# Gathering each group of 512 edges once for all node tiles that visit it, in a six-pass graph kernel

### What is the reference?

```python
# passes 0, 1: two attention layers; pass 2: attention with edge features (kind A)
e = leaky_relu(alpha_s[src] + alpha_d[dst])
m = segment_max(e, dst); w = exp(e - m[dst]); z = segment_sum(w, dst)
out = segment_sum(w[:, None] * h[src], dst) / z
# passes 3, 4: gated convolution (kind B)
msg = sigmoid(k[dst] + q[src]) * v[src]
agg = zeros.at[dst].add(msg)
# pass 5: MLP on the edge, maximum per node (kind C)
h = relu(concat([x[dst], x[src] - x[dst]]) @ W1.T + b1)
agg = segment_max(h @ W2.T + b2, dst)
```

### What does the change do?

A group is now gathered once and stays in its slot for all tiles that visit it: 196 fetches per pass for 220 steps. The walk is three rows of integers in SBUF (WALK): the tile of a step, the group of a step, and the last step that visits a group; engines read them into registers. Attention scores are summed per edge in PSUM (AD, written at an address from a register), and weights are kept per edge and not per step. The source indices stand ready as integers (SRCI). SyncE frees slots: for each group it waits until the last step that visits it is done and then raises slot_free for GpSimd; it also tells VectorE that rows landed, and sends the rows gathered ahead to DRAM, which ScalarE did. ScalarE takes over from SyncE the loads of the edge rows (ROWB) and resets. The columns of edge features are joined after the rows have landed. Preparation loads the edges in edge order as well.

```diff
+NGP = -(-SPANS // U) * U
+KEPT = NGP // 2
 # pool_pass
-            def gather(g):
-                if direct(n, g):
-                    ready, val = idx_ready(n, g)
-                    gate(e, "pool", sem(ready), val)
-                    free, val = rows_free(n, g, -U)
-                    gate(e, "pool", sem(free), val)
-                    fetch(g, f"rows_in{g.slot}")
             if KINDS[n] == "A":
-                steps(e, [(0, fetch_ahead)], KEPT)
-                kept_all(e, n)
-            steps(e, [(0, gather)])
+                for a in range(KEPT):
+                    if a >= U:
+                        e.wait_ge(sem(f"kept_out{a % U}"), 16 * (n * FILLS[a % U] + a // U))
+                    fetch(2 * a + 1, a % U, f"ahead_in{a % U}")
+            for p in range(NGP):
+                if KINDS[n] == "A" and p % 2 == 1:
+                    continue
+                if p >= U:
+                    e.wait_ge(sem("slot_free"), n * (NGP - U) + p - U + 1)
+                elif KINDS[n] == "A":
+                    e.wait_ge(sem(f"kept_out{p}"), 16 * (n + 1) * FILLS[p])
+                fetch(p, p % U, f"rows_in{p % U}")
+        def sp_keep(e, n):
+            for a in range(KEPT):
+                e.wait_ge(sem(f"ahead_in{a % U}"), 64 * (n * FILLS[a % U] + a // U + 1))
+                e.dma_start(kept_d[a:a + 1, :, :].rearrange("o p (q w) -> p (o q) w", q=Q),
+                            G[:, a % U, :, 0:WT]).then_inc(sem(f"kept_out{a % U}"), 16)
+        def sp_relay(e, n):
+            if KINDS[n] == "A":
                 kept_all(e, n)
+            for p in range(NGP):
+                if p >= U:
+                    last = e.value_load(WALK[0:1, 4 * P + p - U:4 * P + p - U + 1], min_val=0, max_val=NG - 1)
+                    e.wait_ge(sem(RELEASED[KINDS[n]]), last + (RBASE[n] * NG + 1))
+                    e.sem_inc(sem("slot_free"), 1)
+                if KINDS[n] == "A":
+                    if p % 2 == 1:
+                        e.dma_start(G[:, p % U, :, 0:WT],
+                                    kept_d[p // 2:p // 2 + 1, :, :].rearrange("o p (q w) -> p (o q) w", q=Q))\
+                            .then_inc(sem(f"kept_in{p % U}"), 16)
+                elif p >= 1:
+                    ready, val = rows_in(n, At(p - 1))
+                    e.wait_ge(sem(ready), val)
+                    e.sem_inc(sem("landed"), 1)
 # sp_stream's load of ROWB becomes act_rows, gated on the "act" engine
 # pe_scores
+                span = span_of(e, g)
                     for k in range(3):
-                        mm = e.matmul(cand, OT[:, g.par(2), q * P:(q + 1) * P],
-                                      KS[:, bass.ds(t, 1), k, 0:1].rearrange("p a o -> p (a o)").to_broadcast([P, TILES]),
-                                      start=False, stop=(k == 2))
+                        mm = e.matmul(AD[:, bass.ds(span * Q + q, 1)], OT[:, g.par(2), q * P:(q + 1) * P],
+                                      KS[:, bass.ds(t, 1), k, 0:1].rearrange("p a o -> p (a o)"),
+                                      start=False, stop=True, skip_group_check=True)
 # dve_segments
+            v(e.tensor_tensor(s, s, AD[:, 0:VP], ALU.add))
 # pe_pick, kind A
+                    p = span_of(e, g)
+                    gate(e, "pe", sem("rows_joined"), p + (n * NGP + 1))
 # act_pass, kind A
                 def join(g):
-                    gate(e, "act", sem("picked"), grp(n, g, a=-U))
+                    ready, val = rows_in(n, g)
+                    gate(e, "act", sem(ready), val)
-                steps(e, [(0, act_indices(e, n)), (1, join), (1, fields)])
+                steps(e, [(0, join)], NGP)
 # dve_pass
                 def weigh(g):
+                    p = span_of(e, g)
                     gate(e, "dve", sem("picked"), grp(n, g, a=-2))
-                    gate(e, "dve", sem("group_fields"), grp(COPIED[n], g))
-                    one_hots(e, g, lambda q: GF[:, g.par(2), 0, q:q + 1], weighted=True)
+                    one_hots(e, g, lambda q: FLD[:, F_DREL, bass.ds(g.times(Q, q), 1)],
+                             weight=lambda q: FLD[:, F_W, bass.ds(p * Q + q, 1)])
             def pre(g):
-                ready, val = rows_in(n, g)
-                gate(e, "dve", sem(ready), val)
+                p = span_of(e, g)
+                gate(e, "dve", sem("landed"), p + ((n - 3) * NGP + 1))
 # the scalar engine's program
                 if KINDS[n] == "A":
-                    act_ahead(e, n)
+                    steps(e, [(0, act_rows(e, n))], after_head=(lambda: act_moments(e)) if n == 2 else None)
                     act_segments(e, n)
```

More of the change, by code:

```diff
@@ L38 @@
 NG = -(-(SPANS + TILES - 1) // U) * U
-KEPT = NG // 2
+NGP = -(-SPANS // U) * U
+KEPT = NGP // 2
 VB = -(-NG * Q // P)
 VP = VB * P
-REC = 6 * P
-NF = 11
-F_SRC, F_DREL, F_EREL, F_A0, F_A1, F_M, F_XW, F_SHI, F_W, F_SLO, F_S = range(NF)
+REC = 3 * P
+NF = 10
+F_DREL, F_EREL, F_A0, F_A1, F_M, F_SHI, F_W, F_SLO, F_XW, F_S = range(NF)
+V_DREL, V_EREL, V_A0, V_A1, V_SRC, V_SHI, V_W, V_SLO, V_PAD = range(9)
+NV_ = 9
 WT = D + 1
@@ L148, in build @@
         tv_d = nc.dram_tensor("tv_d", [VB, P], i32)
+        walk_d = nc.dram_tensor("walk_d", [6, P], i32)
         kept_d = nc.dram_tensor("kept_d", [KEPT, P, Q * WT], f32)
@@ L187, in build @@
         FLD = sb("FLD", [P, NF, VP])
-        TVR = sb("TVR", [1, VP], i32)
+        WALK = sb("WALK", [1, 6 * P], i32)
+        SRCI = sb("SRCI", [P, VP], u32)
         AS = sb("AS", [P, TILES])
@@ L226, in build @@
         PADR = tmp("PADR", [1, REC + 1], i32)
-        REC_S = flat(FLD)[:, 0:VB * REC].bitcast(i32).rearrange("p (v r) -> p v r", r=REC)
-        VF = tmp("VF", [P, NF - 1, VB, P])
+        WSK = tmp("WSK", [P, 32])
+        VTG = tmp("VTG", [P, 32])
+        VG_I = tmp("VG_I", [P, 2], i32)
+        VG = tmp("VG", [P, 2])
+        CMPG = tmp("CMPG", [P, 2, TILES - 1])
+        WK = tmp("WK", [P, 3, 2])
+        WKI = tmp("WKI", [P, 3, 2], i32)
+        cut = lambda a, r: flat(FLD)[:, a:a + VB * r].rearrange("p (v r) -> p v r", r=r)
+        REC_V = cut(0, REC).bitcast(i32)
+        REC_P = cut(VB * REC, REC).bitcast(i32)
+        SRC_P = cut(2 * VB * REC, P).bitcast(i32)
+        ATT_P = cut(2 * VB * REC + VP, 2 * P)
+        VF = tmp("VF", [P, NV_, VB, P])
         prep.close()
-        IDX = sb("IDX", [P, U, Q], u32)
         G = sb("G", [P, U, Q, 128])
@@ L250, in build @@
         HT = sb("HT", [D, 2, Q * P])
-        B = [pb(f"bank{k}", [P, 512]) for k in range(8)]
+        B = [pb(f"bank{k}", [P, 512]) for k in range(2)]
+        AD = pb("spread_dst", [P, 1024])
+        B += [AD[:, 0:512], AD[:, 512:1024]] + [pb(f"bank{k}", [P, 512]) for k in range(4, 8)]
         block = ctx.enter_context(nc.Block())
@@ L277, in build, with pgrp, fills @@
         PREP = [None, None, None, 0, 1, 2]
[L279 to L285, removed]
-        def rows_in(n, g):
[L289 to L294, removed]
+        RELEASED = {"A": "picked", "B": "msg_ready", "C": "pre_ready"}
+        RBASE = [0, 1, 2, 0, 1, 2]
+        def pgrp(n, g, per=1, a=0):
+            return g.times(per, n * NGP * per + per + a * per)
+        def fills(n, slot):
+            return (n if slot % 2 == 0 else max(0, n - 3)) * (NGP // U)
+        def rows_in(n, g):
+            if KINDS[n] == "A" and g.c % 2 == 1:
+                return f"kept_in{g.slot}", g.rounds(16, n * (NGP // U) * 16 + 16)
+            return f"rows_in{g.slot}", g.rounds(64, fills(n, g.slot) * 64 + 64)
         FILLS = [-(-(KEPT - s) // U) for s in range(U)]
-        def ahead(n, g, per, a=0):
-            return g.rounds(per, n * FILLS[g.slot] * per + per + a * per)
         def kept_all(e, n):
@@ L308, in pool_pass, with fetch @@
             e.wait_ge(sem("table_written"), 16 * TABLE_PARTS * (n + 1))
-            def fetch(g, done):
+            def fetch(p, slot, done):
                 for q in range(Q):
                     e.indirect_dma_start(
-                        out=G[:, g.slot, q, 0:w], out_offset=None, in_=tabs[n][:, :],
-                        in_offset=bass.IndirectOffsetOnAxis(ap=IDX[:, g.slot, q:q + 1], axis=0),
+                        out=G[:, slot, q, 0:w], out_offset=None, in_=tabs[n][:, :],
+                        in_offset=bass.IndirectOffsetOnAxis(ap=SRCI[:, p * Q + q:p * Q + q + 1], axis=0),
@@ L330, in pool_pass @@
-            if KINDS[n] == "A":
-                steps(e, [(0, fetch_ahead)], KEPT)
-                kept_all(e, n)
-            steps(e, [(0, gather)])
[L335 to L353, removed]
@@ L355, in sp_kept @@
-        def sp_kept(e, n):
-            kept_all(e, n)
[L359 to L369, removed]
+            if KINDS[n] == "A":
+                for a in range(KEPT):
+                    if a >= U:
+                        e.wait_ge(sem(f"kept_out{a % U}"), 16 * (n * FILLS[a % U] + a // U))
+                    fetch(2 * a + 1, a % U, f"ahead_in{a % U}")
@@ new lines, in sp_relay @@
+        def sp_relay(e, n):
+            if KINDS[n] == "A":
```

(165 more changed lines are left out.)

71 lines of the change are left out of this document (13 added, 58 removed).

### What did one profiled run look like?

One profiled execution on the slowest core, in us unless ns is written; L12 is line 12 of the kernel. 1 busy time (PEld: TensorE's weight loads), 2 busy tenths in 40 slices (PEclk: granted clock), 3 DMA queues, 4 the chain that ended last, 5 costly groups with the idle time before them and its releaser, 6 DMA issues. The chain is left out here.

```text
span 7323.1 us, 178292 instructions
## 1 busy us (share of the span) xinstructions
PE 4499.6 (61%) x39928; PEld 3648.7 (50%) x39929; DVE 4147.7 (57%) x13344; ACT 1033.3 (14%) x4045; POOL 5186.3 (71%) x5298
## 2 busy tenths in 40 slices
PE   3551677555177655437755555555555555999998
PEld 2441666444166634336654555544555443555554
DVE  7982555798155556435564444444444445777777
ACT  0000122000022100012211111111111111333332
POOL 3777677677677667767757777775777775777775
PEclk7555555555555555555555555555555555555555
DMA  4885222588323259833223333322333332332222
GB/s 104 170 167 80 47 52 52 123 168 164 46 52 52 47 120 188 153 46 53 52 54 78 77 78 78 77 69 72 78 78 78 77 77 52 65 65 65 65 65 51
DMA packets 848742, 610.38 MB, mean 83 GB/s; under 512 B 487176, under 2 KB 763504, under 8 KB 848687
## 3 DMA queue, kind: packets, MB, share of 16 engines
q1 hardware_dynamic: 498350, 328.23, 20.2%
q0 software_dynamic: 169520, 235.13, 17.3%
q10 hardware_dynamic: 180817, 46.36, 2.9%
HBM read 557.22 MB, written 54.42 MB: 84 GB/s over the span
## 5 line engine op out<-in xcount | busy, mean ns | idle before, releaser
L312 POOL DMA_INDIRECT G<-tab_d,IDX x5280 | 5178.0, 981 | 2052.5 <-issue 1411.4
L603 PE MATMUL bank<-G,OEF 128*128 128x68 f32 x5280 | 1204.8, 423 | 472.2 <-DMA G<-tab_d,IDX 451.8
L603 PEld LDWEIGHTS bank<-G,OEF 128*128 128x128 f32 x5280 | 1150.3, 330 | 527.1 <-issue 526.9
L603 PE MATMUL bank<-MSG,OEF 128*128 128x64 f32 x3520 | 853.8, 424 | 679.2 <-DVE MSG L759 675.0
L603 PEld LDWEIGHTS bank<-MSG,OEF 128*128 128x128 f32 x3520 | 783.4, 327 | 737.3 <-issue 717.6
L727 DVE TENSOR_SCALAR OEF<-iotab,GF 128x128 f32<-128x128 bf16 (+1 forms) x3520 | 929.5, 341 | 194.9 <-issue 104.2
L751 DVE TENSOR_TENSOR PR<-bank,G 128x256 f32<-128x256 f32 x660 | 280.5, 425 | 1171.2 <-DMA G<-tab_d,IDX 1160.6
L417 PE MATMUL bank<-ATB,OT 128*128 128x25 bf16 x7920 | 523.1, 182 | 664.1 <-DVE OT L394 548.4
L587 PE MATMUL bank<-KS,OT 128*128 x7920 | 620.5, 240 | 343.5 <-DVE PR L751 284.8
L720 DVE TENSOR_TENSOR ACC<-ACC,bank 128x68 f32 (+1 forms) x1320 | 287.7, 218 | 901.2 <-PE bank L603 639.3
L417 PEld LDWEIGHTS bank<-ATB,OT 128*128 128x128 bf16 x7920 | 428.4, 105 | 713.2 <-issue 663.0
(11 more groups left out here) (288 smaller groups left out, 3742.3 us busy)
## 6 DMA issues: line engine op xcount, KB each, us to landing
ROWB<-rows_d SPq DMA_DIRECT2D x660, 256.0 KB
G<-tab_d,IDX POOLq DMA_INDIRECT x5280
ROWB<-rows_d SPq DMA_DIRECT2D x660, 128.0 KB
kept_d<-G ACTq DMA_DIRECT2D x330, 130.0 KB
G<-kept_d SPq DMA_DIRECT2D x330, 130.0 KB
OHC<-rows_d SPq DMA_DIRECT2D x220, 64.0 KB
tab_d<-TB SPq DMA_DIRECT2D x4, 512.0 KB, 3.2
tab_d<-TB SPq DMA_DIRECT2D x6, 227.5 KB, 4.2
```

Source lines behind the costliest of these rows:

```text
L312: e.indirect_dma_start(out=G[:, g.slot, q, 0:w], out_offset=None, in_=tabs[n][:, :], in_offset=bass.IndirectOffsetOnAxis(ap=IDX[:, g.slot, ...
L603: mm = e.matmul(B[5 + g.par(2)][:, 0:w], OEF[:, g.par(2), q * P:(q + 1) * P], src(g, q), start=(q == 0), stop=(q == Q - 1))
```

### How fast was the old version?

| | before |
|---|---|
| time, median of 3 runs | 7313.92 us |
| span of the profiled execution | 7323.1 us |
| GpSimd (POOL) busy | 5186.3 us, 71% |
| TensorE (PE) busy | 4499.6 us, 61% |
| VectorE (DVE) busy | 4147.7 us, 57% |
| ScalarE (ACT) busy | 1033.3 us, 14% |
| DMA traffic | 610.38 MB, mean 83 GB/s |

### What was expected?

The prediction took GpSimd's gathers to set the pace of most of the kernel. It summed 7314 - 355 (attention) - 230 (gated) - 25 (last pass) + 10 (preparation) = 6714 us, 8 times in 10 between 6560 and 6880 us.

### Faster or slower?

Slower: a run takes 2.6% more time than it did.

The changed kernel takes 7499.98 us (median of 4 runs, 7492.23 to 7503.14) against 7312.74 us before (median of 4 runs): 1.0255 times as long, 95% interval 1.0243 to 1.0268. Slower by 187 us, where 600 us less was forecast.

The account below looks back on a forecast made before the run.

Parts of the forecast that it names:

- GpSimd's gathers set the pace, and 24 fewer per pass save 120 us: Most of the kernel: 196 gather groups per pass instead of 220, at 5.0 us each, if nothing else becomes the limit.
- the two gated passes: Gated passes: expected to follow GpSimd, since PE and VectorE had room; 2 x 115 = 230 us saved.
- the scores and maxima run under the gathers: Attention passes, first stage: SyncE relieves ScalarE, so segment maxima overlap gathers; about 65 us plus GpSimd's 18 us wait saved.
- The sums gain 35 us a pass: Attention passes, gather stage: 98 groups worth 60 us, counted as 35 for PE steps, later joining and slots through SyncE.
- Together the attention passes gain 118 us each: Three attention passes: first-stage and gather-stage savings together, about 118 us a pass, 355 us in all.
- The last pass gains 25 us, preparation costs 10: Last pass: PE nearly full and its 220 steps stay, so only 25 us saved; preparation perhaps 10 us more.
- The way to the other side: All 1320 steps: register reads and SyncE relay add two 0.3 us waits each, 790 us, ending about 7500 us.
- slower: Whole kernel: the changed kernel takes longer than the one before; chance 0.04, against 0.95 for faster by over 0.2%.

### Why was the prediction wrong?

The main cause of the 187 us by which the kernel became slower: in the three attention passes TensorE (scores) and VectorE (sums) have to read the group's number from SBUF into a register in every step and compute addresses from it, and this runs in the engine's own instruction queue, in line with the matmuls and one-hots, in stages where it ends up on the path. This costs 705 us, more than the rest of the change saves (some 520 to 540 us). With both places freed of it (scores added into fixed PSUM columns, weights taken at the step's number, which gives up the right values but no matmul or one-hot) the kernel took 6795.25 us and not 7499.98 us, against 7338.97 us of the kernel before on the same chip; with the scores alone freed 7021.27 us, with the sums alone 7276.47 us; with the reads kept but unused, 7212.5 us.

- *GpSimd's gathers set the pace, and 24 fewer per pass save 120 us.* Right for the two gated passes: 115 us each were forecast, 110.2 and 115.6 us came. Their steps read the group's number on VectorE too, but with about 5 us of gathers per group there was room for it.
- *In the attention passes the scores and maxima run under the gathers, which saves 65 us and an 18 us wait.* This step failed. It took the score stage as it was, 474 us in pass 0, and had no term for the new read of the group's number in TensorE's queue. TensorE was 27.68 of 50 us busy, but the busy time leaves out the queue's register work. The stage went to 661 us and outlasted the advance gathers (they end at 656 us, the scores at 790 us), so the maxima did not run under the gathers, and the sums began 699 us after the pass's first gather and not 638 us. The gap of 131 us between scores and scans became 9 us only because the scores filled it. With both places freed of reading the group's number the overlap came as forecast: the scans started at 619 us, under gathers that ended at 674 us, and the sums began 554 us after the first gather, 84 us earlier than before the change, where 65 + 18 us were forecast.
- *The sums gain 35 us a pass.* They lost 55 us in pass 0 (611 us, not 556). I asked whether TensorE's steps fit and whether SyncE's return of slots would cost time, and did not ask about VectorE's queue, whose step grew past the pace of the gathers (2.78 us; 98 groups at 5.0 us over 220 steps are 2.23 us). With the weights taken at the step's number the stage took 534 us, 22 us better than before the change.
- *Together the attention passes gain 118 us each.* They lost 117.0, 126.7 and 158.8 us. With these reads gone from both places the three passes gained 102 to 104 us each: the sum was about right for a kernel without them. (TensorE's own read of the group's number in the sums stayed in all four trial kernels.)
- *The last pass gains 25 us, preparation costs 10.* It gained 5.5 us; TensorE was already 1089.31 of 1130 us busy there before the change. Preparation cost 7 us.
- *The way to the other side, register reads and SyncE's relay in all 1320 steps at 0.6 us, 7500 us in all.* The time came out the same, and register reads were indeed what cost, but that the figure agrees is luck, since the account differs: the reads cost nothing visible in the gated passes, and the last pass did not get longer; in the attention passes reads and addresses cost 0.82 us a step in the scores (661 against 480 us) plus 0.35 us in the sums (611 against 533 us), measured against the kernel with both places freed. The relay was not the main cost, as the 6795.25 us came with it in place. I gave "slower" a chance of 0.04, though the trace of the kernel before already had the price of a read: TensorE's reads of the tile's number took a median of 303 ns and the register instructions behind them up to 165 ns, 1320 times.

```profile
L402 PEldq TENSOR_LOAD <-TVR x1320: 298/303/808, 119.9 to 7275.0; - x189
```

The Trainium skill, "DMA: Bandwidth & Descriptors", section "Latency and other measured facts", states a floor of about 600 ns for a `tensor_load`. The TENSOR_LOAD records here, which read from SBUF into a register, have medians of 302 to 307 ns, and a whole read with the register instructions about it took about 0.6 us; the measured load decides.

### What carries over to other kernels?

A profile's busy share says nothing of the engine's instruction queue: before a value from memory is made to steer an engine's addresses, count the loads and register instructions in each step, add them to the busy time, and hold that against the step of the stage's limit. Here TensorE's 1.2 us of work in a 2.16 us score step had room for one read but not for a second: with the second read kept and its value unused the step took 2.62 us, with the addresses 3.00 us. A saving on one engine is only worth what the next one can follow, and it is best asked stage by stage: the same change gave 226 us in two passes and took 402 us in three others.

### What did the runs show of the hardware?

- A read of a value from SBUF into a register of TensorE or VectorE took about 0.30 us for the load (medians of 302 to 307 ns), with register instructions of 151 ns (TensorE) or 190 ns (VectorE) behind it. In TensorE's queue the two reads of a score step stood one behind the other (the loads at 300.7 and 301.7 us in the step looked at), and the next matmul started after both, at 302.65 us.
- A read whose value was not used still cost more than half of what the read cost with its addresses. In pass 0 it made 96 of the 181 us by which the scores were longer than with both places freed, and 55 of the 78 us in the sums.
- The rest of the address cost in the scores, 85 us a pass or 0.39 us a step, is more than the three further register instructions of 46 to 79 ns per step that the trace records; where the remainder goes was not tried.
